# Attention steps put in order by a list scheduler at build time, with the norms folded into weights and the router merged into the output projection

### Which function is being tuned?

```python
def attention(q, k, v, scale):          # per head, 16 heads of 16
    return softmax(q @ k.T * scale) @ v

# step 1, cross attention
q = layernorm(x) @ xWq.T + xbq
k, v = ctx @ xWk.T + xbk, ctx @ xWv.T + xbv          # 154 keys, no mask
x = x + attention(q, k, v, 1/4) @ xWo.T + xbo

# step 2, a block of its own on y = layernorm(x); the result is added to x
y = layernorm(x)
h = rmsnorm(y, ln1_w)
q = rmsnorm(rope(h @ Wq + bq), qn_w)                 # 16 heads
k = rmsnorm(rope(h @ Wk + bk), kn_w)                 # 4 heads, repeated
v = h @ Wv + bv
o = attention(q, k, v, 1/4)                          # causal, 1024 keys
o = o * sigmoid(o @ Wg + bg)                         # per head
y2 = y + o @ Wo + bo
h2 = rmsnorm(y2, ln2_w)
e = argmax(h2 @ Wr + br)                             # one of 8 experts
u1, u2 = split(h2 @ W1[e] + b1[e])                   # 256 -> 2 x 512
out = x + y2 + (u1 * sigmoid(u2)) @ W2[e] + b2[e]
```

### What was edited?

- Each step of the attention is an entry of a table with its engine, an assumed length in ns, what it needs, which PSUM or SBUF buffer it takes and which it frees. `Plan` goes through the entries at build time, takes the one that can start first by these lengths, and so makes an order for each engine and shares out the buffers. The list of slots and ranks is gone. Each engine has its own order, fixed at build time.
- The host gives x also in turned form (`xT`); it goes straight into the q projection. The mean is taken out of the weights once (each column's mean is subtracted), and the factor of the layernorm is applied to the result in fp32. The normalised x and its turn on TensorE are gone.
- The second layernorm and the rmsnorm behind it are folded in the same way: the raw x1 is turned, the weights hold ln1 and have their column means taken out, and one factor of each row, worked out on GpSimd from the variance alone, multiplies the projections.
- The router's weights (times ln2) are 8 more columns of the q, k, v projection and 8 more of the output projection; their sum, scaled, gives the logits. The turn of h2 and the router's own matmuls are gone.
- y0, its bias and base are worked out on GpSimd. The kernel before had y0 and base on VectorE.
- The keys and values of the context have two buffers each. A batch begins every 40 units of the table's order.
- At the start the weights are scaled, summed on TensorE and centred.

```diff
-X_EVERY, X_BATCH = 5, 47
...
-def order():
-    slots = {}
...
+X_EVERY, X_BATCH, KEYS_AT = 5, 40, 21
+PE, DVE, ACTE, POOL, SP = "pe", "dve", "act", "pool", "sp"
+U, M, EX = "u", "m", "e"
+N_BUFS = {U: 2, M: 3, EX: 5}
+LAG = {PE: 250, DVE: 120, ACTE: 120, POOL: 120, SP: 0}
...
+def work():
+    todo = {}
+    def x(what, X, r=0):
+        return (what, r, X % ST, X // ST) if X >= 0 else None
+    def add(engine, length, when, name, *needs, take=None, free=(), lag=None):
+        todo[name] = (engine, length, when, [n for n in needs if n], take, free, LAG[engine] if lag is None else lag)
...
+    def cross(X):
+        t = lambda what, r=0: x(what, X, r)
+        old = lambda what, n=1, r=0: x(what, X - n, r)
+        k, b = X % ST, X // ST
+        at = X_BATCH * b + X_EVERY * k
+        add(DVE, 620, at, t("stats0"), old("rstd"), ("store_base", 0, k, b - 2) if b >= 2 else ("turn_q", 0, k, 0) if b else None)
+        add(POOL, 1750, at + 0.2, t("rstd"), t("stats0"), old("split", 2))
+        add(PE, 900, at + 1, t("q"), old("turn_q", 2), take=M)
+        add(DVE, 2650, at + 2, t("split"), t("q"), t("rstd"), old("turn_q"), free=[t("q")])
+        add(SP, 60, at + 2.5, t("turn_q"), t("split"), old("key", 2, 2), lag=3900)
+        for c in range(6):
+            add(PE, 260 if c < 5 else 100, at + 4 + c / 3, t("row", c), t("turn_q"), ("Kx", 1, 0, b), take=M)
+            add(DVE, 600 if c < 5 else 800, at + 4.5 + c / 3, t("max", c), t("row", c), old("max", 1, 5), old("shift"), free=[t("row", c)])
...
+        add(PE, 1000, at + 12.5, t("xo"), t("on_copy"), take=M)
+        add(DVE, 1050, at + 13, t("x1"), t("xo"), t("rstd"), old("y0"), free=[t("xo")])
+        add(PE, 400, at + 13.5, t("x1_turn"), t("x1"), take=M)
+        add(ACTE, 380, at + 13.8, t("x1_copy"), t("x1_turn"), old("qkv"), free=[t("x1_turn")])
+        add(POOL, 1400, at + 13.6, t("roots"), t("x1"), old("rope", 2), old("yr", 2))
+        add(POOL, 2000, at + 14.5, t("y0"), t("roots"))
+        add(PE, 1450, at + 14.5, t("qkv"), t("x1_copy"), ("centre", 0, 0, 0), take=M)
+        add(DVE, 3350, at + 15.5, t("rope"), t("qkv"), t("roots"), old("keys"), old("yr"), x("flush", ST * (b - 1) - 1), free=[t("qkv")])
+        add(POOL, 4050, at + 16, t("h_rs"), t("rope"))
+        add(POOL, 600, at + 17, t("yr"), t("h_rs"), t("y0"))
...
+                add(PE, 450, pair, s, t("turn_qs"), t("turn_k"), take=U)
+                add(ACTE, 1000, pair + 0.3, e, s, take=EX, free=[s])
+                if PAIRS[p][1] == n:
+                    add(POOL, 1130, pair + 0.6, ("mask",) + s[1:], e)
+                add(PE, 600, pair + 1, v, ("mask",) + s[1:] if PAIRS[p][1] == n else e, old("flush") if p == FIRST[n] else None, free=[e])
...
+        add(PE, 1050, end + 3.6, t("wo"), t("gt"), take=M)
+        add(DVE, 600, end + 4.2, t("x2"), t("wo"), t("y0"), t("yr"), old("base"), old("h2"), old("square"), free=[t("wo")])
+        add(ACTE, 600, end + 4.4, t("square"), t("x2"), old("s_rs"))
+        add(POOL, 750, end + 4.5, t("base"), t("x2"), old("store_h2"), old("store_base"))
+        add(POOL, 800, end + 4.6, t("s_rs"), t("square"), old("h2"))
+        add(DVE, 660, end + 5.2, t("h2"), t("s_rs"), old("store_h2"), old("store_base"))
...
+        ctx_of(b)
     for X in range(T):
-        for r in range(X_STEPS):
-            at(x_start(X) + X_AT[r], "x", r, X % ST, X // ST)
-        for n in range(3):
-            at(x_start(X) + X_AT[8], "key", n, X % ST, X // ST)
-    pair, tail = -1, -TAIL_EVERY
-    for Y in range(T):
-        b, n = Y // ST, Y % ST
-        pair = max(pair, x_start(Y) + X_AT[18] + 3)
-        for r in range(2):
-            at(pair - 2, "prep", r, n, b)
-        for p in range(FIRST[n], FIRST[n] + n + 1):
-            pair += 1
-            for half in range(2):
-                at(pair, "scores", p, half, b)
-                at(pair + 1, "values", p, half, b)
-        at(pair + 1, "flush", 0, n, b)
-        tail = max(pair + 2, tail + TAIL_EVERY)
-        for r in range(TAIL_STEPS):
-            at(tail + TAIL_AT[r], "tail", r, n, b)
-    for s in sorted(slots):
-        yield from sorted(slots[s], key=rank)
...
+        cross(X)
+        own(X)
...
+class Plan:
+    def __init__(self):
+        todo = work()
+        self.steps = {e: [] for e in LAG}
+        self.place, uses = {}, {(w, i): 0 for w, n in N_BUFS.items() for i in range(n)}
+        free_at = dict.fromkeys(uses, 0)
+        end, engine_free = {}, dict.fromkeys(LAG, 0)
+        missing = {name: len(entry[3]) for name, entry in todo.items()}
+        users = {name: [] for name in todo}
+        for name, entry in todo.items():
+            for n in entry[3]:
+                users[n].append(name)
+        takers = {w: sorted((n for n, entry in todo.items() if entry[4] == w), key=lambda n: todo[n][2]) for w in N_BUFS}
+        ready_at = {name: 0 for name, n in missing.items() if n == 0}
+        while ready_at:
+            best = None
+            for w in takers:
+                while takers[w] and takers[w][0] in end:
+                    takers[w].pop(0)
+            for name, t in ready_at.items():
+                engine, _, when, _, take, _, _ = todo[name]
+                t = max(engine_free[engine], t)
+                if take:
+                    open_ = sorted(f for (w, _), f in free_at.items() if w == take)
+                    t = max(t, open_[0 if name == takers[take][0] else 1])
+                if best is None or (t, when) < best[0]:
+                    best = (t, when), name
+            (start, _), name = best
+            assert start < NEVER, name
+            engine, length, _, _, take, free, lag = todo[name]
+            del ready_at[name]
+            self.steps[engine].append(name)
+            engine_free[engine] = start + length
+            end[name] = start + length + lag
+            for n in users[name]:
+                missing[n] -= 1
+                if missing[n] == 0:
+                    ready_at[n] = max(end[q] for q in todo[n][3])
+            if take:
+                key = min((t, w, i) for (w, i), t in free_at.items() if w == take)[1:]
+                self.place[name] = key + (uses[key],)
+                uses[key] += 1
+                free_at[key] = NEVER
+            for n in free:
+                free_at[self.place[n][:2]] = end[name]
+        assert len(end) == len(todo)
+        self.length, self.end = max(end.values()), end
...
-        Kx = sb("Kx", [P, H, P + KR], bf16)
-        Vx = lend(H * 32).rearrange("p (h n) -> p h n", n=32)
-        Vr = lend(H // 4 * P).rearrange("p (h n) -> p h n", n=P)
+        Kx = [sb(f"Kx{i}", [P, H, P + KR], bf16) for i in range(2)]
+        Vx = [lend(H * 32).rearrange("p (h n) -> p h n", n=32) for i in range(2)]
+        Vr = [lend(H // 4 * P).rearrange("p (h n) -> p h n", n=P) for i in range(2)]
...
+            def load_xT(X):
+                sp.dma_start(x_T[X % 2].rearrange("p (k n) -> p k n", k=2), a["xT"][X].rearrange("(k p) n -> p k n", p=P)).then_inc(s_xT[X % 2], 16)
...
+                if what == "roots":
+                    pool.wait_ge(ev("mv1"), X + 1)
+                    pool.tensor_scalar(squares[:, 0:1], mv[1][:, 1:2], EPS_LN, None, ALU.add)
+                    pool.tensor_scalar(squares[:, 1:2], mv[1][:, 1:2], 1.0 + EPS_RMS, EPS_LN * EPS_RMS, ALU.mult, ALU.add).then_inc(ev("squares"), 1)
+                    pool.wait_ge(ev("squares"), X + 1)
+                    if X >= 2:
+                        _, rd, _, after = turn("qkv", 0, (X - 2) % ST, (X - 2) // ST)
+                        pool.wait_ge(rd, after)
+                    pool.tensor_tensor(roots[X % 2][:], squares[:], minus_half[:, 0:2], ALU.pow).then_inc(ev("roots"), 1)
+                    pool.wait_ge(ev("roots"), X + 1)
+                    pool.tensor_scalar(ratio[X % 2][:], roots[X % 2][:, 1:2], roots[X % 2][:, 0:1], squares[:, 1:2], ALU.mult, ALU.mult).then_inc(ev("ratio"), 1)
+                if what == "y0":
+                    pool.wait_ge(ev("ratio"), X + 1)
+                    y = row(b, k, y0)
+                    pool.tensor_scalar(y, row(b, k, xb), mv[1][:, 0:1], roots[X % 2][:, 0:1], ALU.subtract, ALU.mult).then_inc(ev("y0"), 1)
+                    pool.wait_ge(ev("y0"), X + 1)
+                    pool.tensor_tensor(y, y, b_o[:], ALU.add).then_inc(ev("y0_biased"), 1)
...
+                if what == "yr":
+                    pool.wait_ge(ev("ratio"), X + 1)
+                    pool.tensor_scalar(row(b, k, yr_all), qkv[:, QK:QKR], ratio[X % 2][:], None, ALU.mult).then_inc(ev("yr"), 1)
+                    pool.wait_ge(ev("yr"), X + 1)
+                    pool.tensor_tensor(row(b, k, yr_all), row(b, k, yr_all), r_const[:], ALU.add).then_inc(ev("yr_const"), 1)
+                if what == "base":
+                    pool.wait_ge(ev("x2"), Y + 1)
+                    pool.wait_ge(s_st, 32 * Y + 32)
+                    pool.tensor_tensor(base[:], x2, row(b, k, xb), ALU.add).then_inc(ev("base"), 1)
...
```

(199 more changed lines are left out.)

663 lines of the change are left out of this document (300 added, 363 removed).

### What did one profiled run look like?

The page is one execution under the profiler, slowest core; times in us unless marked ns, Lnnn a source line. Parts: engine busy times, 40 slices in busy tenths (PEclk is TensorE's granted clock), DMA queues, the critical chain, the costliest instruction groups (busy, mean ns, idle before and its releaser), DMA issues. The chain is left out here.

```text
span 1240.2 us, 21228 instructions
## 1 busy us (share of the span) xinstructions
PE 1031.9 (83%) x6994; PEld 572.8 (46%) x6995; DVE 802.4 (65%) x2121; ACT 557.9 (45%) x849; POOL 469.6 (38%) x626
## 2 busy tenths in 40 slices
PE   2667878898688888977899898788898389999996
PEld 2544444344454434444454444444332246666663
DVE  4688787857977795787858758778641634444442
ACT  0224445665445566634455665344676032222220
POOL 3145444324543351354433334344420024434432
PEclk9688999999888999997889999888999589999999
DMA  6223321322223122223221213442124722222220
GB/s 193 48 43 78 73 60 36 77 48 52 64 64 72 42 56 69 52 47 62 60 47 35 60 26 69 122 130 52 35 56 178 279 60 63 68 72 63 68 72 30
DMA packets 185269, 89.39 MB, mean 72 GB/s; under 512 B 157472, under 2 KB 178208, under 8 KB 185152
## 3 DMA queue, kind: packets, MB, share of 16 engines
q1 hardware_dynamic: 177952, 63.49, 21.4%
q0 software_dynamic: 4992, 15.34, 4.1%
q10 hardware_dynamic: 2240, 9.44, 2.0%
HBM read 36.73 MB, written 13.76 MB: 41 GB/s over the span
## 5 line engine op out<-in xcount | busy, mean ns | idle before, releaser
L873 ACT ACTIVATE E<-ps_u 128x1024 f32<-128x1024 f32 (+1 forms) x384 | 368.7, 989 | 263.6 <-PE ps_u L727 180.6
L741 PE MATMUL ps_o<-E,Va 128*32 128x512 f32 x1152 | 175.2, 628 | 7.5 <-POOL E L534 6.9
L814 PE MATMUL ps_u<-W,E 128*128 x312 | 143.2, 602 | 0.6 <-DVE E L1225 0.6
L608 PE MATMUL ps_m<-b 128*128 128x256 f32 (+1 forms) x384 | 127.6, 459 | 9.2 <-DVE mx L1042 5.3
L727 PE MATMUL ps_u<-W 97*128 97x512 bf16 x396 | 123.4, 402 | 10.3 <-ACT E L873 10.2
L505 POOL TENSOR_TENSOR h_rs<-safe_h_rs,minus_half 128x20 f32<-128x20 f32 x32 | 118.1, 3690 | 2.7
L1042 DVE TENSOR_REDUCE mx<-ps_m 128x3 f32<-128x462 f32 x192 | 102.9, 578 | 16.5 <-PE ps_m L655 15.0
L859 ACT ACTIVATE b<-ps_m 128x256 f32<-128x256 f32 (+1 forms) x128 | 54.5, 436 | 121.3 <-PE ps_m L603 95.6
L534 POOL TENSOR_SCALAR_AFFINE_SELECT E<-E 128x1024 f32<-128x1024 f32 x64 | 76.1, 1202 | 63.3 <-ACT E L873 63.3
L859 ACT ACTIVATE ps_u<-b 128x1024 f32 x39 | 40.0, 1028 | 122.7 <-DVE E L1236 96.1
L608 PEld LDWEIGHTS ps_m<-b 128*128 128x128 f32 x384 | 73.3, 205 | 36.1 <-issue 7.3
(11 more groups left out here) (182 smaller groups left out, 1768.7 us busy)
## 6 DMA issues: line engine op xcount, KB each, us to landing
b<-in_b ACTq DMA_DIRECT2D x8, 640.0 KB, 8.3
W<-in_x SPq DMA_DIRECT2D x32, 128.0 KB, 2.4
token_rows<-base SPq DMA_DIRECT2D x32, 128.0 KB, 1.7
token_rows<-h SPq DMA_DIRECT2D x32, 128.0 KB, 1.7
W<-in_L_ffn_W ACTq DMA_DIRECT2D x4, 1024.0 KB, 8.9
W<-in_L_ffn_W SPq DMA_DIRECT2D x4, 1024.0 KB, 8.5
W<-in_L_ffn_W SPq DMA_DIRECT2D x8, 512.0 KB, 8.7
b<-in_xw SPq DMA_DIRECT2D x4, 256.0 KB, 4.5
```

The costliest lines, as they stand in the source:

```text
L608: mm = pe.matmul(dst, xT_[:, k * P:(k + 1) * P], w[:, k], start=(k == 0), stop=(k == 1), skip_group_check=True)
L741: mm = pe.matmul(ps_o[32 * g:32 * g + 32, :], Va[b % 2][:, i, g], E[e][:, (g % 2) * 512:(g % 2) * 512 + 512], start=(r == FIRST[n]), stop= ...
L814: mm = pe.matmul(dst, xT[i][:, k * P:(k + 1) * P], w, start=False, stop=(k == 1), skip_group_check=True)
L873: act.activation(E[e][:, 0:width], ps_u[i][:, 0:width], ACT.Exp).then_inc(rd, 1)
```

### How long did it take before?

| | |
|---|---|
| profiled execution | 1241.97 us, span 1240.2 us |
| mean granted TensorE clock | 0.922 |
| PE (TensorE matmul) busy | 1031.9 us, 83% of the span |
| PEld (weight loads, beside PE) | 572.8 us, 46% |
| DVE (VectorE) busy | 802.4 us, 65% |
| ACT (ScalarE) busy | 557.9 us, 45% |
| POOL (GpSimd) busy | 469.6 us, 38% |

### What happened to the run time?

The kernel now needs 4.4% less time.

The changed kernel takes 1186.13 us (median of 4 runs, 1182.81 to 1187.29) where the kernel before takes 1238.7 us (4 runs): a ratio of 0.9559, 95% interval 0.9521 to 0.9598, or 52.6 us off the time.

The account below looks back on a forecast made before the run. TensorE was taken as nearest to full in the attention: about 715 us of work at 83 to 84% gives 857 us; with 273 us behind it 1130, plus a longer start, 1135 us; 8 in 10 between 1085 and 1185.

Parts of the forecast that it names:

- the 273 us behind the attention: Sorting and the 39 expert tiles after the last tile's h2 copy at 966.63 us; claimed untouched by the change.
- the engine nearest to its limit in the attention: In the attention's middle no engine is full; TensorE was claimed nearest, 168.39 of 200 us, with VectorE at 151.75.
- TensorE's work in the attention: Matmuls of about 784 us in 967 us; 74 us removed, some 5 us added back, leaving about 715 us.
- 2.3 us of TensorE's work less per tile, 74 us in all: Per tile, four router matmuls, two turns of h2 and two of the normalised x leave TensorE, over 32 tiles.
- TensorE's share of the attention: Order by lengths, second context buffers and closer batches lift it from 81% to 83 to 84%: 857 us, not 883.
- fuller ramps: The new order, second context buffers and closer batches should fill the ramps; TensorE was busy 39.24 of 60 us at the end.
- some 55 us of work off VectorE: VectorE loses xn, y0, hh and base, about 1.7 us per tile or 55 us.
- 45.2 us for the root ahead of hh: VectorE's wait before hh, claimed to go because the factor is wanted only behind the projection.
- the breaks between batches: Gaps in the attention that order by lengths, second context buffers and closer batches should fill; no separate size given.
- the strongest way to a slower kernel: Wrong lengths stall engines at fixed queues' heads; at 72% TensorE share, attention 993 us, kernel 1266 us; slower: 0.04.
- the forecast's sum: About 715 us of TensorE work at 83 to 84% share gives 857 us of attention; with 273 us, 1130 us.

### Why the direction was right and half of the gain was missing

The main cause of the measured outcome: the order made at build time parted the two halves of each pair's values matmuls, which the kernel before issued one behind the other and which run beside each other only as neighbours. That raised their busy time from 175.2 to 290.8 us and cost most of what the change saved elsewhere. With the two halves made one step of the table again (and the order planned anew) the kernel took 1117.4 us instead of 1186.1; the kernel before, with its halves parted, took 1339.2 us instead of 1240. On the other side, the new order, the shorter chains and the second context buffers took 94 us off when the halves were kept together and TensorE had the work of before (1148.1 us). Parting the halves costs about as much, 94.6 us from there. What remained of the gain is what the removed work on TensorE is worth: with it put back the changed kernel took 1242.7 us, the time of before.

Point by point:

- The forecast left the 273 us behind the attention as they were. Right: 271.8 us before, 271.7 after.
- It took TensorE to be the engine nearest to its limit in the attention. Right, more so than thought: it was busy 197.34 of 200 us in the middle, where it had been 168.39, while VectorE stayed at 153.
- It let TensorE's work in the attention fall from 784 to 715 us, its other matmuls costing what they did. This is the step that failed. The work came to 828 us (793 before, counted up to the search for the best expert; the forecast's 784 was 9 us short). The values matmuls were taken over at their old cost, though the diff makes a step of each half and lets anything stand between them. They cost 115.6 us more. With the halves together the busy time of the attention was 736 us, 21 above the sum.
- It counted 2.3 us of TensorE's work less per tile, 74 us in all. Over-sized. Put back, the same instructions raised its busy time by 44 us. The sum took count times mean length; but neighbouring matmuls overlap, and the busy time of the same groups had the answer: in the kernel before the router's 116 records filled 19.3 us, where 116 times 275 ns are 31.9.
- It had the order and the second buffers lift TensorE's share of the attention from 81 to 83 or 84%. Under-sized: it was 91% (828.18 of 909 us), partly because the parted halves kept it busy with nothing gained; with the halves together it was 87% (735.80 of 847). The lift came with a better clock: 1.00 in the middle for 0.94.
- It expected fuller ramps. No: from 25 to 150 us TensorE was busy 91.24 us after, 88.38 before, and around the end of the attention 66% after, 65% before. The gain lies between.
- It took some 55 us of work off VectorE. Right: 632 us in the attention for 686.
- It had VectorE no longer wait 45.2 us for the root ahead of hh (the normalised input of the projections). Right, that wait is gone from its list, but VectorE's idle time in the attention hardly fell (283 to 277 us). The read of the projections waits 18.6 us for its matmul (29.8 before) and 16.8 us for nothing that the profile shows, and the row maximum of the cross attention waits 57.8 us for its matmul (15.0 before): VectorE now waits for a full TensorE.
- It gave the second context buffers a part in filling the breaks between batches. Right and small: with one buffer the kernel took 1204.3 us, 18 us more.
- It named as the strongest way to a slower kernel that the assumed lengths are off and engines stand before the head of a queue. The lengths were off: half a pair was put at 600 ns and filled 1.01 us (290.8 us over 288 halves), or next to nothing right behind its twin. What it cost was not idle time but the array's width.

The errors went opposite ways. Against the forecast's sum the attention had 113 us more busy time of TensorE (828 for 715) and 61 us less idle time (81 for 142); the difference, 52 us, is what was missing. That the second made up for half of the first is luck, as part of that idle time went only because the parted halves filled it. The time, 1186.13 us, landed 1 us above the upper end of the range of 1085 to 1185, and the ratio on the same chip (0.9559 of 1238.59, or 1184 us) 1 us below it. The direction rested on removed work that is worth some 50 us with the halves apart, so it came out for a reason that the forecast had.

Why a fixed order cannot mend this on the chip: the Trainium skill says in "TensorEngine Tiling (Array Packing)", Key Properties, that tiles operate independently and can run weight loads and matmuls in parallel. The traces agree: two matmuls in two column groups took 1.05 us, four in four groups 1.06. The Trainium skill's "TensorE: Matmul & The Clock Gate", Part 3, says that matmuls keep program order in start and end. The trace agrees as far as it goes: in the changed kernel two halves stand at 499.78 and 501.30 us with scores between them, and each takes its full 1.05 us.

What stays open: how the 94 us that the order, the shorter chains, VectorE's smaller work and the second buffers bring together divide between them, and how much of it is the better clock. With one context buffer in the changed kernel, halves apart, the buffers are worth 18 us; ordering the changed kernel by slot numbers alone, with no lengths (1520.6 us), was no stand-in for the old order. Also open is why the put-back work cost 30.8 us when the halves were together although TensorE's busy time rose by only 6.9 us (973.3 to 980.2) and its idle time in the attention by 22 (111 to 133): the clock was a little higher (0.951 for 0.936), and the order was planned anew.

### What carries over to other kernels?

When a scheduler takes over an order that was made by hand, look for pairs of instructions that are cheap only as neighbours (matmuls in different column groups of the array: here four took 1.06 us and two 1.05), and make them one step of its table. Price work on TensorE by the busy column of a group, not by count times mean length; if after a change the busy time rises while count and mean do not (here 175.2 to 290.8 us for 1152 records of 628 and 604 ns), less runs side by side. A fuller engine is not yet progress: compare its busy time with the work in it before reading a share of 98% as a good order.

### What did the runs show of the hardware that was not expected?

- Four matmuls of 32 columns each in four column groups took 1.06 us, two of them 1.05 us, at the full clock of 2.4 GHz. At the lower level of 1.2 GHz (granted clock 0.50 from 641.5 to 643.5 us) the four took 1.94 us in the kernel before:

```profile
...
641.53 1.94 PE L741 MATMUL ps_o<-E,Va 128*32 128x512 f32 x8
...
```

- Idle time of TensorE did not absorb added TensorE work by itself: the kernel before had 175 us of it in the attention, was given 120 us more busy time there by parting the halves (793 to 913), and became 99 us longer, with 154 us still idle.
- The granted clock was mostly higher where TensorE was fuller, but not in step with it. Between 300 and 500 us it was 0.94 with 168 of 200 us busy (kernel before) and 1.00 with 197 (changed kernel), but 0.93 with 176 in the kernel before with its halves parted. In the whole run it was 0.961 for the changed kernel and 0.936 with the halves together, so that mending the values matmuls gave back a part of the better clock.
